# Moving the split of the first head's bias behind later roots, and the second stack's loads behind the last keys and queries

### What is the reference?

```python
q = split_heads(layernorm(x) @ Wq.T + bq)
k = split_heads(ctx @ Wk.T + bk)
v = split_heads(ctx @ Wv.T + bv)
scores = q @ k.T / sqrt(16) + relative_bias        # bias (1, 16, 512, 512), common to all batches
scores = where(mask, scores, -inf)
x = x + tanh(g_xattn) * (softmax(scores) @ v @ Wo.T + bo)
P = layernorm(x) @ U1
x = x + tanh(g_ffn) * (gelu(P @ V1 + b1) @ U2 @ V2 + b2)
```

### What was edited?

Four moves, with no computation added or taken away. GpSimd splits the first head's bias after the roots of batches 4 and 5 (counted from 0) and no longer all after that of batch 2, and sets the ones column of the values after that of batch 3. SyncE loads the split parts into `turn` after the stores of batch 6 and no longer after those of batch 3. ScalarE issues the first half of the loads of the second stack after the high part of the last keys, and the second half, with the second head's bias, after the high part of the last queries; before, all of them were issued ahead of the copies that they now follow.

```diff
--- before.py
+++ after.py
@@ -372,7 +372,7 @@
                 if i in (2, 4):
                     for t in range(i - 2, i):
                         sp.dma_start(bias_q[:, 0, t], bias_v[0][:, t]).then_inc(bias_in[0][t], 16)
-                if i == 3:
+                if i == B - 2:
                     sp.wait_ge(mask_copied, 16 * 4)
                     sp.wait_ge(part_done, 8)
                     for c in range(TT):
@@ -532,10 +532,11 @@
             nc.gpsimd.tensor_copy(ident_3[:, :], ones_3[:, :]).then_inc(ident_3_done, 1)
             for i in range(2, B):
                 reciprocal_root(i, moments, var_eps, root_done)
-                if i == 2:
+                if i == 4:
                     split_bias(0)
+                if i == 5:
                     split_rest(0)
-                if i == 4:
+                if i == 3:
                     nc.gpsimd.memset(v_all[:, :, :, DH:VC], 1.0).then_inc(ones_col, 1)
             pool.wait_ge(ctx_low, B)
             split_bias(1)
@@ -662,11 +663,11 @@
                         act.dma_start(raw_odd[:, t], bias_tv[1][:, t]).then_inc(raw_in[1], 16)
                 if i + 2 < B:
                     load_x(i + 2)
-                if i >= B - 2:
+                if i == B - 2:
                     for z in range(2):
                         for u in range(2):
                             act.wait_ge(parts_stored[z][u], 16 * 2)
-                    load_stack(i - (B - 2), 0)
+                    load_stack(0, 0)
                 if i + 1 < B:
                     ctx_parts(i + 1)
                 if i == 0:
@@ -678,13 +679,11 @@
                 if i == 0:
                     act.wait_ge(bq_scaled, 1)
                 copy_values(i)
-                if i >= B - 2:
-                    load_stack(i - (B - 2), 1)
+                if i == B - 2:
+                    load_stack(0, 1)
                 high_part(1, i)
                 if i == B - 1:
-                    act.wait_ge(w_low, 4)
-                    for t in range(PIECES):
-                        act.dma_start(bias_q[:, 1, t], bias_v[1][:, t]).then_inc(bias_in[1][t], 16)
+                    load_stack(1, 0)
                 if i + 2 < B:
                     act.wait_ge(ctx_low, i + 1)
                     load_ctx(i + 2)
@@ -767,6 +766,10 @@
                     ins = nc.scalar.activation(n_h[:, j, :], n_in[:, u, j, :], ACT.Identity, bias=bv_col[:, j:j + 1])
                 ins.then_inc(n_high, 1)
 
+            load_stack(1, 1)
+            act.wait_ge(w_low, 4)
+            for t in range(PIECES):
+                act.dma_start(bias_q[:, 1, t], bias_v[1][:, t]).then_inc(bias_in[1][t], 16)
             act.wait_ge(qk_low[1], B)
             for u in range(2):
                 act.wait_ge(parts_stored[1][u], 16 * (B // 2))
```

### Where does the old version spend its time?

The page is one execution under the profiler, slowest core; times in us unless marked ns, Lnnn a source line. Parts: engine busy times, 40 slices in busy tenths (PEclk is TensorE's granted clock), DMA queues, the critical chain, the costliest instruction groups (busy, mean ns, idle before and its releaser), DMA issues. The chain is left out here.

```text
span 677.5 us, 12615 instructions
## 1 busy us (share of the span) xinstructions
PE 619.3 (91%) x4188; PEld 284.4 (42%) x4188; DVE 518.5 (77%) x1454; ACT 509.5 (75%) x597; POOL 219.7 (32%) x292
## 2 busy tenths in 40 slices
PE   8869994999999999999999999999998789999997
PEld 7658871223232333323232333232232346566663
DVE  4736659779898899889899989899997755655642
ACT  4746751589998998999899999999898755555543
POOL 5542122045035026027116116225200324444420
PEclk9989996589999999999999999999999989999999
DMA  6658998677797787687787787777754231434001
GB/s 200 222 206 307 345 386 293 129 174 199 198 232 188 179 211 199 173 223 186 184 212 184 194 212 180 195 216 180 199 160 124 78 110 55 115 96 120 32 32 62
DMA packets 80561, 121.74 MB, mean 180 GB/s; under 512 B 21606, under 2 KB 35302, under 8 KB 80495
## 3 DMA queue, kind: packets, MB, share of 16 engines
q10 hardware_dynamic: 38336, 67.66, 37.4%
q1 hardware_dynamic: 42030, 53.24, 26.6%
q0 software_dynamic: 128, 0.03, 0.0%
HBM read 78.26 MB, written 29.88 MB: 160 GB/s over the span
## 5 line engine op out<-in xcount | busy, mean ns | idle before, releaser
L900 DVE CUSTOM_DVE_ANT_0 late<-ps,bias_q 128x512 f32<-128x512 f32 x512 | 329.3, 683 | 42.2 <-PE ps L1116 37.2
L745 ACT ACTIVATE p_sb<-ps 128x1024 f32<-128x1024 f32 x256 | 251.7, 1022 | 38.2 <-PE ps L1163 26.5
L1176 PE MATMUL ps<-p_sb,v_all 128*17 128x512 f32 x1024 | 137.5, 609 | 8.1 <-ACT p_sb L745 7.3
L1116 PE MATMUL ps<-k_st,q_st 49*128 49x512 f32 x512 | 130.0, 503 | 13.0 <-DVE mx L900 10.8
L584 ACT ACTIVATE ps<-seed_t 128x1024 f32<-128x1024 f32 x123 | 126.5, 1029 | 18.8 <-issue 13.1
L1163 PE MATMUL ps<-q_st,k_st 51*128 51x512 f32 x512 | 123.9, 479 | 14.2 <-ACT ps L584 5.6
L1116 PEld LDWEIGHTS ps<-k_st,q_st 49*128 49x128 f32 x512 | 50.5, 191 | 140.2 <-DVE mx L900 119.8
L1163 PEld LDWEIGHTS ps<-q_st,k_st 51*128 51x128 f32 x512 | 48.8, 187 | 88.3 <-issue 48.7
L1148 PE MATMUL ps<-turn,ident 96*32 96x512 bf16 x1024 | 80.8, 393 | 0.7 <-ACT p_sb L745 0.7
L506 POOL TENSOR_TENSOR o_turned<-o_turned,o_recip 128x256 f32<-128x256 f32 x32 | 19.9, 623 | 180.1 <-DVE o_recip L939 180.1
L812 ACT ACTIVATE hT<-ps,b_col 128x512 f32<-128x512 f32 x64 | 39.7, 690 | 18.1 <-PE ps L1232 18.1
(11 more groups left out here) (114 smaller groups left out, 861.8 us busy)
## 6 DMA issues: line engine op xcount, KB each, us to landing
bias_q<-xattn_relative_bias_dram ACTq DMA_DIRECT2D x60, 256.0 KB, 5.1
qk_parts_dram<-even_parts SPq DMA_DIRECT2D x8, 1024.0 KB, 7.0
k_st<-qk_parts_dram ACTq DMA_DIRECT2D x64, 128.0 KB, 3.0
seed_t<-in_bias_turned_dram ACTq DMA_DIRECT2D x32, 256.0 KB, 2.8
values_dram<-o_sb SPq DMA_DIRECT2D x32, 256.0 KB, 2.5
q_st<-qk_parts_dram SPq DMA_DIRECT2D x58, 128.0 KB, 4.0
turn<-late ACTq DMA_DIRECT2D x32, 192.0 KB, 3.6
turn<-parts_even ACTq DMA_DIRECT2D x28, 192.0 KB, 3.9
```

The lines of the kernel that those rows point to most:

```text
L745: nc.scalar.activation(p_sb[:, n % RING], ps[:, bank:bank + 2, :], ACT.Exp).then_inc(exp_done, 1)
L900: nc.vector.tensor_tensor_reduce(out=t_sb[:, s, :], in0=ps[:, score_bank(j), :], in1=bias_q[:, h % 2, qt, :], scale=1.0, scalar=LOWEST, op ...
L1116: nc.tensor.matmul(ps[:, score_bank(2 * i + s), :], q_st[at:at + ROWS_S, u, pair, qt * P:(qt + 1) * P], k_st[at:at + ROWS_S, u, pair, :], ...
L1176: ins = nc.tensor.matmul(ps[VW * g:VW * g + VC, O_BANK, :], v_all[:, h, TT * b + kt, :], p_sb[:, ORDER.index((kt, pair)), s, :], start=(k ...
```

### How fast was the old version?

| what | value |
|---|---|
| median of 3 runs (lowest to highest) | 677.5 us (676.09 to 681.97) |
| profiled execution: its own time, its span | 679.25 us, 677.5 us |
| PE busy | 619.3 us (91%) |
| DVE busy | 518.5 us (77%) |
| ACT busy | 509.5 us (75%) |
| POOL busy | 219.7 us (32%) |
| DMA | 121.74 MB, mean 180 GB/s |
| mean granted clock of TensorE | 0.964 |

### Faster or slower?

The edit saved 1.2% of the run time.

| what | before | after |
|---|---|---|
| median (lowest to highest) | 677.16 us (676.09 to 681.97, 4 runs) | 669.26 us (667.89 to 671.67, 4 runs) |
| ratio, 95% interval | | 0.988 (0.9838 to 0.9923) |
| span of the profiled execution | 677.5 us | 667.4 us |
| mean granted clock of TensorE in it | 0.964 | 0.973 |

The kernel became 7.9 us faster by the medians. The two profiled executions differ by 10.1 us: that of the kernel before took 679.25 us by its own time, 2.1 us above its median, that of the changed kernel 669.17 us, close to its median.

A forecast was written before the change was run, and what follows sets the result against it. TensorE was taken to set the pace in the first part, VectorE's score passes to bind afterwards. Sum: 677.5 - 6.6 - 1 = 669.9 us, range 665.5 to 675.5.

The forecast's parts named there:

- The hole, predicted at 6.6 us, all of it on the path: In the first part of the kernel, TensorE's 6.58 us idle before 48.11 us falls away, gaining 6.6 us in full.
- The split fits into later pauses: GpSimd's two bias pieces, about 2.3 and 4.5 us, fit waits of some 8 to 9 us between roots.
- The low clock behind the hole, estimated at 1 us: Some TensorE products after the gap ran at the 1.2 GHz level; losing that gains an estimated 1 us.
- The transfers don't give it back: Later transfers should give back none of the gain, as the DMA engines stood idle in the same gap.
- The end of the first stage nets zero: ScalarE's 3.74 us issue wait goes; last queries gain at most 2 us; VectorE may wait 1 to 2 us; zero net.

### Why was the prediction right, and where its sizes were off?

The predicted time was 669.9 us, measured were 669.26 us. That the two lie within 0.7 us is partly luck, as the runs of the changed kernel alone spread over 3.8 us, one term was mis-sized and one gain in the profiles was not foreseen, as told below; the mechanism and the size of the main term were right. The main cause of the gain is the hole in TensorE's work that GpSimd's bias split had made: TensorE stood idle for 6.58 us before its query products of batch 2, as VectorE waited 10.09 us for a root that GpSimd could only make after waiting for the bias load and splitting it (45.35 us, taken in the prediction as the time of the root, is the start of VectorE's shift that reads it; GpSimd made the root from 43.95 to 45.24 us). With the split behind later roots these products start 6.70 us earlier. With the split alone put back the kernel took 680.03 us, beside 675.41 us of the kernel before on the same chip (ratio 1.0042, 1.0 to 1.0083), with a hole of 6.54 us: nothing of the gain is left. With ScalarE's loads of the second stack and the second head's bias alone put back it took 670.16 us beside the same 675.41 us (ratio 0.9889, 0.9801 to 0.9978), where the whole change had 0.988.

- **The hole, predicted at 6.6 us, all of it on the path: right.** The start of the query products moved from 48.11 to 41.41 us. Part-way it also holds: with only the first 2.3 us of the split ahead of the root, the hole was 2.08 us. Of GpSimd's 9.65 us wait for the load, most cost nothing: the statistics were ready at 35.27 us and the load let the split start at 37.24 us, so the wait held the root up by 2.0 us and the splitting, until 43.95 us, by 6.7 us. The chain is one of program order on two engines: GpSimd's root behind GpSimd's split, and VectorE's low parts behind the shift that needs the root. The Trainium skill says so of these queues on the page "PSUM — Partial Sum Buffer", section "Engine vs sequencer instructions": they are strictly first in, first out. The trace agrees: the statistics were ready at 35.27 us, and no VectorE work ran until the shift at 45.35 us, although the copies that the next two of its instructions read had been written by ScalarE by 37.3 us:

```profile
35.08 1.27 ACT L626 ACTIVATE v_parts<-ps,qk_b 128x512 fp32r<-128x512 f32 x2 [2.98 <-PE ps L1062]
...
36.24 1.02 ACT L584 ACTIVATE xT_h<-ps 128x1024 fp32r<-128x1024 f32 x1
```

- **The split fits into later pauses: right.** It ran at 47.36 and 57.37 us without waiting for its load, and the root behind it still waited 4.21 us for its statistics, so it delayed nothing.
- **The low clock behind the hole, estimated at 1 us: mis-sized.** The twelve products behind the hole took 4.41 us before and 2.72 us after, so the term was 1.69 us.
- **The transfers don't give it back: right.** The DMA engines had been mostly idle in the hole (share 0.30 at 40 to 50 us) and worked there after the change (0.97). The products behind the hole had ended 8.39 us earlier, and TensorE's first score products, near the end of the first stage, still came 8.11 us earlier, so only 0.3 us were lost on the way.
- **The end of the first stage nets zero: right in sum.** The last queries' low parts gained another 1.4 us, and the 1.25 us wait of VectorE for the second head's bias took it back; the second stage's first products, those that bring in the turned bias, came 8.15 us earlier, against 8.11 at the first scores. But the price of these loads was read in the kernel before, where the `turn` loads came earlier. With the `turn` loads late and the loads of the second stack and bias put back to their early places, ScalarE's copy of the last queries waited 5.16 us on issuing, and the second stage began 2.9 us later than with the whole change. So in the trace these moves do save time once the `turn` loads are late.
- **Not foreseen: the start of the second stage.** Between its first bias products and the fifth time that TensorE weighs the values, the changed kernel gained another 2.2 us in the profiled executions, since TensorE came back to 2.4 GHz near 126 us and in the kernel before near 140 us. Measured from the first bias products that is about 12.5 us against 18. It was 12 us with the stack and bias loads put back, which has no hole near 41 us, and 19 and 21 us with the whole split or its first piece put back, which have one, each in a single profiled execution. That the missing hole causes this was not shown. The medians differ by 7.9 us, close to the 8.15 us gained by the first bias products; the profiled execution of the kernel before lay 2.1 us above its median, so these 2.2 us may belong to that execution and not to the change.

### What carries over to other kernels?

Follow an idle stretch of the busiest engine back through the engines' program order, to the instruction that was waiting though its inputs were ready: a lightly used engine (GpSimd was busy for 32% of the span) can hold the whole pipeline by doing slow work one place too early. Put such work behind the small result that others wait for, into a pause that is longer than it, and after its own load has landed. Loads issued by an engine that also computes can hold up its next copy when the DMA engines are full (ScalarE's copies waited 3.74 us in the kernel before and 5.16 us with the stack and bias loads put back, at DMA shares of 1.04 and 1.05), so read their price again after another group of loads has moved.

### What did the runs show of the hardware that was not expected?

A short hole can cost more than its length. With only the first piece of the split put back, TensorE's clock fell 1.3 us after it had started again behind an idle time of 2.08 us, and the twelve products behind it took 4.26 us in place of 2.72. The fall does not follow each time: all five traces have an idle time of about 2.6 us before 30.5 us, and four of them show a clock of 0.83 at 30 to 40 us, one shows 1.00. In that one, with the stack and bias loads put back, an idle time of 2.45 us before 60.90 us brought no fall either. Executions of one kernel also spread with the mean granted clock: of the 19 of the kernel before on one chip, the five of 678 us and more had 0.953 to 0.964, the others 0.965 to 0.969.
